# Latent attention: two-pass scores with the keys' parts in row halves, and inverse sums applied to the head outputs

**Profiler page.** The page is one execution under the profiler, slowest core; times in us unless marked ns, Lnnn a source line. Parts: engine busy times, 40 slices in busy tenths (PEclk is TensorE's granted clock), DMA queues, the critical chain, the costliest instruction groups (busy, mean ns, idle before and its releaser), DMA issues. The chain is left out here.

```text
span 2332.7 us, 42050 instructions
## 1 busy us (share of the span) xinstructions
PE 2080.3 (89%) x14854; PEld 1731.0 (74%) x14854; DVE 1752.0 (75%) x5180; ACT 749.6 (32%) x1431; POOL 429.0 (18%) x438
## 2 busy tenths in 40 slices
PE   5658999999999999999999996899899899889987
PEld 4447788888888889888888885666676666767675
DVE  5755887798788888888889885586685858676684
ACT  4434022112211222012211220454554545454452
POOL 4323133212331133113311331100000000000000
PEclk9877999999999999999999998999999999999999
DMA  5450000000000000000000001000000000000000
GB/s 162 165 180 12 8 7 13 13 7 7 13 13 9 8 10 13 13 7 7 13 13 7 7 10 64 18 2 27 0 27 0 27 16 11 27 0 27 0 19 10
DMA packets 51147, 57.97 MB, mean 25 GB/s; under 512 B 4001, under 2 KB 46241, under 8 KB 51105
## 3 DMA queue, kind: packets, MB, share of 16 engines
q1 hardware_dynamic: 48928, 53.23, 7.1%
q10 hardware_dynamic: 2176, 4.19, 0.5%
HBM read 40.64 MB, written 16.78 MB: 25 GB/s over the span
## 5 line engine op out<-in xcount | busy, mean ns | idle before, releaser
L740 PE MATMUL b_bank<-key_up,key_rows 128*128 128x256 f32 x2048 | 452.4, 380 | 0.0
L740 PEld LDWEIGHTS b_bank<-key_up,key_rows 128*128 128x128 f32 x2048 | 388.1, 191 | 58.0 <-issue 7.2
L731 PE MATMUL b_bank<-b_weigh_v,b_hot_u 128*128 128x64 f16 x4096 | 250.5, 252 | 53.3 <-DVE key_rows L944 51.0
L56 PE MATMUL b_bank<-b_x_hi,b_key_lo 128*128 128x256 f32 x1024 | 290.7, 284 | 0.0
L731 PEld LDWEIGHTS b_bank<-b_weigh_v,b_hot_u 128*128 128x128 f16 x4096 | 241.9, 127 | 61.0 <-DVE b_weigh_v L933 58.0
L57 PE MATMUL b_bank<-b_x_lo,b_key_hi 128*128 128x256 f32 x1024 | 285.9, 279 | 0.0
L58 PE MATMUL b_bank<-b_x_hi,b_key_hi 128*128 128x256 f32 x1024 | 285.5, 279 | 0.0
L805 ACT ACTIVATE key_rows<-b_bank 128x512 f32<-128x512 f32 x256 | 153.3, 599 | 289.6 <-PE b_bank L58 289.6
L1450 ACT ACTIVATE c_probs<-c_score,c_nmax 128x576 f32<-128x576 f32 x256 | 189.0, 740 | 175.4 <-DVE c_nmax L1562 171.1
L800 ACT ACTIVATE b_expo<-b_delta 128x64 f32<-128x64 f32 x32 | 8.2, 257 | 670.9 <-DVE b_coords L871 670.8
L1562 DVE TENSOR_REDUCE c_nmax<-c_score 128x1 f32<-128x576 f32 x256 | 188.0, 753 | 24.5 <-PE c_score L58 24.0
(11 more groups left out here) (220 smaller groups left out, 3759.6 us busy)
## 6 DMA issues: line engine op xcount, KB each, us to landing
a_xa<-in_x_dram SPq DMA_DIRECT2D x8, 512.0 KB, 3.5
a_xr<-in_x_dram SPq DMA_DIRECT2D x8, 512.0 KB, 4.8
key_rows<-in_L_ffn_key_in_dram SPq DMA_DIRECT2D x8, 512.0 KB, 4.8
key_up<-in_L_ffn_key_out_dram SPq DMA_DIRECT2D x8, 512.0 KB, 5.8
x_rows<-a_x SPq DMA_DIRECT2D x8, 512.0 KB, 3.5
x_norm_t<-a_xt ACTq DMA_DIRECT2D x8, 512.0 KB, 2.8
b_x_raw<-x_norm_t SPq DMA_DIRECT2D x16, 256.0 KB, 2.7
b_x_rows<-x_rows SPq DMA_DIRECT2D x16, 256.0 KB, 2.6
```

The source lines that it names most:

```text
L56: pe.matmul(out, w_lo, x_hi, start=start, stop=False)
L731: last = pe.matmul(o, hot_u[h][:, m, :], weigh_v[h][:, m, k, :, :], start=(k == 0), stop=(k == 1))
L740: last = pe.matmul(up_b[t][:, 0:D], gated[:, v, t * P:(t + 1) * P], key_up[:, v, :], start=(v == 0), stop=(v == NV - 1))
```

**Old kernel.**

| | before |
|---|---|
| median of 3 runs | 2332.93 us (2331.31 to 2334.82) |
| profiled execution, its own time | 2334.46 us |
| its span in the trace | 2332.7 us |
| PE busy over the span | 2080.3 us (89%) |
| DVE busy | 1752.0 us (75%) |
| ACT busy | 749.6 us (32%) |
| mean granted TensorE clock | 0.971 of full |

**Computes.**

```python
H, Dh = (8, 64)
scale = Dh ** (-0.5)
xn = layer_norm(x, ln_media_w, ln_media_b)        # the context, 64 rows per batch
zn = layer_norm(latents, ln_lat_w, ln_lat_b)      # the latents, 512 rows per batch
q = (zn @ Wq).reshape(b, Nz, H, Dh).transpose(0, 2, 1, 3)
kv_in = jnp.concatenate([xn, zn], axis=1)         # 576 keys per batch
k = (kv_in @ Wk).reshape(b, F, H, Dh).transpose(0, 2, 1, 3)
v = (kv_in @ Wv).reshape(b, F, H, Dh).transpose(0, 2, 1, 3)
sim = jnp.einsum('bhqd,bhfd->bhqf', q * scale, k)
alphas = jax.nn.softmax(sim, axis=-1)
out = jnp.einsum('bhqf,bhfd->bhqd', alphas, v)
...
return out @ Wout
# then x = x + that, and x = x + layernorm(x) @ (ternary weight * scale).T
```

**Modification.** Queries and keys of each head get all 128 rows: the keys' high part in the head's own half of the rows and the low part in the other half, the queries' high part in both halves and the low part in both halves. One pass with the queries' high part and one with the low part make the score. The second copy of the queries is made by DMA. Queries are now projected first, then keys, then values. The probabilities stay unnormalised; the sums of a pair of heads are transposed, inverted on DVE (8 x 128) and spread over rows by four matmuls, and DVE multiplies the pair's head output by them, where ACT copied it out before.

```diff
-                    last = three_pass(pe, score_v[k % 2][:, half, :], q_hi[e][:, c, cols], q_lo[e][:, c, cols],
-                                      k_hi[:, c, keys], k_lo[:, c, keys], True, True)
+                    o, keys = score_v[k % 2][:, half, :], k_parts[:, hh, half * F // 2:(half + 1) * F // 2]
+                    pe.matmul(o, q_parts[:, LO, hh, cols], keys, start=True, stop=False)
+                    last = pe.matmul(o, q_parts[:, HI, hh, cols], keys, start=False, stop=True)
...
+            def queries_twice(j):
+                for c in range(CH):
+                    sp.wait_ge(proj_dve.sem, proj_dve.at(j, c + 1))
+                    for e, on, other in halves:
+                        sp.dma_start(q_parts[other, :, 2 * c + e, :].bitcast(F32), q_parts[on, :, 2 * c + e, :].bitcast(F32)).then_inc(twice_in[c].sem, 16)
...
+            def turn_sums(j, c, more):
+                pe.wait_ge(exp_done.sem, exp_done.at(j, 2 * T * (c + 1)))
+                pe.wait_ge(inv_kept.sem, inv_kept.at(j, c + 1 - 1))
...
+                pe.transpose(sum_b[1][0:2 * T, 0:P], sums[:, 2 * T * c:2 * T * (c + 1)], ident[:, :]).then_inc(sums_turned.sem, 1)
+
+            def spread_inverses(j, c):
+                pe.wait_ge(inv_done.sem, inv_done.at(j, c + 1))
+                for t in range(T):
+                    last = pe.matmul(sum_b[1][:, t * P:(t + 1) * P], pair_of[:, t, :, :].rearrange("k e d -> k (e d)"), inv_rows[:, :],
+                                     start=True, stop=True)
+                last.then_inc(inv_spread.sem, 1)
...
                             for fc in slots[t]:
                                 turn_probs(j, hh - 1, fc)
+                            if hh % 2 == 0 and t == 1:
+                                turn_sums(j, hh // 2 - 1, more)
+                            if hh % 2 == 0 and t == 3:
+                                spread_inverses(j, hh // 2 - 1)
...
                 project(i + 1, 2, 5)
                 out_product(i, True)
-                project(i + 1, 6, 11)
+                project(i + 1, 6, 9)
                 ternary_rows(i)
-                project(i + 1, 12, 13)
+                project(i + 1, 10, 13)
                 ternary_product(i)
...
-                        last = act.activation(k_hi[:, u - 10, 0:N], o, ACT.Copy)
+                        last = act.activation(v_rows[:, u - 10, :], o, ACT.Copy)
...
+                        for e, on, _ in halves:
+                            last = act.activation(k_parts[on, 2 * (u - 6) + e, 0:N], o[on, :], ACT.Copy)
...
-                    else:
-                        last = dve.tensor_tensor(k_lo[:, u - 10, 0:N], o, k_hi[:, u - 10, 0:N].bitcast(F32), ALU.subtract)
+                        else:
+                            hh = 2 * (u - 6) + e
+                            last = dve.tensor_tensor(k_parts[other, hh, 0:N], o[on, :], k_parts[on, hh, 0:N].bitcast(F32), ALU.subtract)
...
-            def invert(j, k):
-
-                dve.wait_ge(exp_done.sem, exp_done.at(j, k + 1))
-                dve.reciprocal(inv[:, k:k + 1], sums[:, k:k + 1]).then_inc(inv_done.sem, 1)
-                dve.wait_ge(inv_done.sem, inv_done.at(j, k + 1))
-                p = probs[k // T % 2][:, k % T, :]
-                dve.tensor_scalar(p, p, inv[:, k:k + 1], None, ALU.mult).then_inc(norm_done.sem, 1)
+            def invert_sums(j, c):
+                dve.wait_ge(sums_turned.sem, sums_turned.at(j, c + 1))
+                dve.wait_ge(inv_spread.sem, inv_spread.at(j, c + 1 - 1))
+                dve.reciprocal(inv_rows[:, :], sum_b[1][0:2 * T, 0:P]).then_inc(inv_done.sem, 1)
+
+            def take_heads(j, c):
+                dve.wait_ge(av_done.sem, av_done.at(j, c + 1))
+                dve.wait_ge(inv_kept.sem, inv_kept.at(j, c + 1))
+                dve.tensor_tensor(heads[:, c, :], sum_b[0][:, :], inv_cols[:, :], ALU.mult).then_inc(heads_done.sem, 1)
...
-                        if t > 0 and hh < H:
-                            invert(j, k - 1)
+                        if t == 2 and hh > 0 and hh % 2 == 0:
+                            invert_sums(j, hh // 2 - 1)
+                        if t == 1 and hh in pair_turns:
+                            take_heads(j, pair_turns[hh])
                         if t == 1 and more and hh in pair_turns:
                             prepare(j + 1, chain, pair_turns[hh])
...
+                project(i + 1, 2, 5)
                 add_attention(i, chain, True)
-                project(i + 1, 8, 11)
+                project(i + 1, 8, 9)
                 split_rows(i)
-                project(i + 1, 12, 13)
                 finish(i)
```

More of the change, by code:

```diff
@@ L1018, in attend_latents @@
         ones = sb("c_ones", [P, P])
-        ctx_k_hi = sb("c_ctx_k_hi", [P, CH, B * S], F32R)
-        ctx_k_lo = sb("c_ctx_k_lo", [P, CH, B * S], F32R)
+        ctx_k = sb("c_ctx_k", [P, H, B * S], F32R)
         ctx_v = sb("c_ctx_v", [S, B, INNER])
         xz = sb("c_xz", [P, T, D])
-        xr = sb("c_xr", [P, T, D])
         z0 = sb("c_z0", [P, T, D])
@@ L1029, in attend_latents @@
         z_lo = sb("c_z_lo", [P, C, N], F32R)
[L1030 to L1034, removed]
+        q_parts = sb("c_q_parts", [P, 2, H, N], F32R)
+        k_parts = sb("c_k_parts", [P, H, F], F32R)
         v_rows = sb("c_v_rows", [P, T, INNER])
@@ L1044, in attend_latents @@
         sums = sb("c_sums", [P, H * T])
-        inv = sb("c_inv", [P, H * T])
+        pair_of = sb("c_pair_of", [2 * T, T, 2, DH])
+        inv_rows = sb("c_inv_rows", [2 * T, P])
+        inv_cols = sb("c_inv_cols", [P, N])
         stats = sb("c_stats", [P, T, 6])
@@ L1059, in attend_latents @@
         proj_done, proj_act, proj_dve = sig("c_proj", 14), sig("c_proj_act", 14), sig("c_proj_dve", 8)
-        vctx_done, kctx_done = sig("c_vctx", 1), sig("c_kctx", 2)
+        vctx_done, kctx_done = sig("c_vctx", 1), sig("c_kctx", 1)
         score_done, max_done, exp_done = sig("c_score", 32), sig("c_max", 32), sig("c_exp", 32, 2)
-        inv_done, norm_done = sig("c_inv", 32), sig("c_norm", 32)
+        sums_turned, inv_done = sig("c_sums_turned", CH), sig("c_inv", CH)
+        inv_spread, inv_kept = sig("c_inv_spread", CH, 1), sig("c_inv_kept", CH, 1)
+        twice_in = [sig(f"c_twice_in{c}", 32) for c in range(CH)]
         turned, ev_act, ev_dve = sig("c_turned", 40, 10), sig("c_ev_act", 24, 2), sig("c_ev_dve", 16, 2)
@@ L1068, in attend_latents @@
         SETUP_DVE, SETUP_ACT = 12 + CH, 7 + CH + B
-        dve_own, pool_own = sig("c_dve_own"), sig("c_pool_own")
+        halves = ((0, slice(0, 64), slice(64, 128)), (1, slice(64, 128), slice(0, 64)))
+        HI, LO = 0, 1
+        dve_own, pool_own, sel_made = sig("c_dve_own"), sig("c_pool_own"), sig("c_sel_made")
         block = own.enter_context(nc.Block())
@@ L1074, in attend_latents @@
                  "wv": probs_t[0][:, 0:2, :]}
-        ctx_rows, lin_rows = xr[:, :, :], x3[:, 0:2, :]
-        tern_rows, above, ctx_norm = [heads[:, a:b, :].rearrange("p a b -> p (a b)").rearrange("p (t d) -> p t d", d=D)
+        lin_rows = x3[:, 0:2, :]
+        tern_rows, above, ctx_rows = [heads[:, a:b, :].rearrange("p a b -> p (a b)").rearrange("p (t d) -> p t d", d=D)
                                       for a, b in ((0, 1), (1, 2), (2, 4))]
@@ L1117, in rows_through @@
             def rows_through(j):
-                sp.wait_ge(x3_done.sem, x3_done.at(j, 0))
-                sp.dma_start(xr[:, :, :], x2_dram[bass.ds(j * N, N), :].rearrange("(t p) d -> p t d", p=P)).then_inc(xr_in.sem, 16)
+                sp.wait_ge(kept.sem, kept.at(j, 0))
+                sp.dma_start(x3[:, :, :], x2_dram[bass.ds(j * N, N), :].rearrange("(t p) d -> p t d", p=P)).then_inc(xr_in.sem, 16)
+            def queries_twice(j):
[3 more added lines that the diff above has]
+                        sp.dma_start(q_parts[other, :, 2 * c + e, :].bitcast(F32), q_parts[on, :, 2 * c + e, :].bitcast(F32)).then_inc(twice_in[c].sem, 16)
             def store(j):
@@ L1127, in _ @@
             sp.wait_ge(s_dve.sem, SETUP_DVE)
+            queries_twice(0)
             with sp.Fori(0, B - 1) as i:
@@ L1130, in _ @@
                 load_z(i + 1)
+                queries_twice(i + 1)
                 store(i)
@@ L1139, in _ @@
             chain.link(pool.memset(ones[:, :], 1.0))
-            for s in (exp_done, turned, ev_act, ev_dve, av_done, heads_done, x3_done, f_lo, y_done, kept):
+            pool.memset(pair_of[:, :, :, :], 1.0).then_inc(sel_made.sem, 1)
+            pool.wait_ge(sel_made.sem, 1)
+            pool.affine_select(out=pair_of[:, :, :, :], in_=pair_of[:, :, :, :], compare_op=ALU.is_equal, fill=0.0,
+                               base=0, pattern=[[-1, T], [-T, 2], [0, DH]], channel_multiplier=1).then_inc(sel_made.sem, 1)
+            for s in (inv_spread, inv_kept, exp_done, turned, ev_act, ev_dve, av_done, heads_done, x3_done, f_lo, y_done, kept):
                 pool.sem_inc(s.sem, s.start)
@@ L1156, in _ @@
             rsqrt(first, var_z, rs_z, 0, 2, 1)
```

(103 more changed lines are left out.)

**Outcome.** The edit cost 1.2% of the run time.

The changed kernel takes 2360.23 us (median of 4 runs, 2359.75 to 2361.7) against 2332.48 us for the kernel before (median of 4): ratio 1.0119, 95% interval 1.0101 to 1.0136.

| | before | after |
|---|---|---|
| span of the profiled execution | 2332.7 us | 2358.7 us |
| PE busy | 2080.3 us | 2065.8 us |
| DVE busy | 1752.0 us | 1671.0 us |
| mean granted TensorE clock | 0.971 | 0.966 |

What follows compares the result with a forecast made beforehand. The prediction took TensorE, VectorE and ScalarE waiting for each other in fixed order as the bound. Per batch 6.4 - 1.9 = 4.5 us lost, 31 us over seven, with about 10 to 15 given back: 2350 us, range 2306 to 2368 us.

Steps and rivals of the forecast that it cites:

- The layer norm behind the weighing: Heads 3, 5 and 7: VectorE prepares only after the weighing's end; 6.7 us less 1.3 us, 5.4 us lost per batch.
- shorter scores: Heads 3, 5 and 7: two score passes instead of three take 1.3 us per batch off the layer norm's 6.7 us.
- The even heads: Even heads: added transpose and matmuls eat the 1.07 us that four tiles' shorter scores give; they stay near 7.0 us.
- about 1 us of matmuls: Even heads, TensorE: per pair a transpose and four float32 matmuls, estimated at 1 us, 32 us in all.
- Heads 0 and 1: First two heads of a batch: head 0 gains about 0.5 us, head 1 about 1.2 us.
- The tail: Before the ternary rows: TensorE has four units (5.5 us) instead of six while normalised rows take 7 us; 1 us lost.
- The setup and the last batch: Outside the seven batches: the last batch and the setup, without zeroing, give back about 10 to 15 us.
- The way to the other side: Whole kernel: looser handoffs, layer norm absorbed, 67 - 32 us of TensorE come through, 2298 us; chance of faster 0.25.
- The premise that no single engine bounds a head: Third part: bound by TensorE, VectorE and ScalarE waiting for each other in fixed order; heads 7.0 us, with weighing 10.9 us.

**Why the prediction was right, and where its sizes were off.**

The forecast was 2350 us, slower, and the time came out at 2360.23 us, slower for the reason that was given. The main cause: VectorE works through its list in order, and at heads 3, 5 and 7 the change put a multiplication that must wait for TensorE's 4.6 us weighing of the values ahead of the next batch's layer norm, which used to fill that time. With only these two swapped, the layer norm first, the kernel took 2316.74 us, 43.5 us less, which makes it faster than the kernel before; and in the kernel before, a single added wait that delays the layer norm in the same way made 2363.32 us out of 2333.31 us. Less busy time on both engines didn't help: VectorE's fell by 81 us while the kernel got slower.

The new normalisation has a second cost, the chain of turning, inverting and spreading the sums. Without it the kernel, which then leaves out the division by the sums, took 2317.61 us, 42.6 us less, about 9 us of it from a clock that was down more rarely. The gains of the change cover that cost: with the layer norm first and the chain still there, the kernel is as fast as with the old normalisation and the rest of the change (2316.74 and 2317.56 us). So the chain alone leaves the change a gain of 16.6 us; it takes the order to make it a loss.

Point by point, for one of the seven batches that prepare the next:

- The layer norm behind the weighing: 5.4 us were forecast for heads 3, 5 and 7, as 6.7 us of layer norm less 1.3 us for shorter scores. Measured: head 3 0.75 us; head 5 2.2 us where the clock stays full (13.0 to 13.1 us against 10.9, in the kernel without the inverses and in the kernel before with the layer norm late); from head 7 to the output product 0.13 us (27.19 against 27.06). Together 3.1 us. The kernel with the layer norm first splits this: its three stretches are 0.8, 0.8 and 0.85 us shorter than before, 2.4 us where 1.3 were forecast, and the late layer norm adds 1.5, 2.9 and 1.0 us to them, 5.4 us where 6.7 were forecast. Why 1.3 us of the layer norm cost nothing was not taken apart.
- Not foreseen: stretches of half TensorE clock. Head 5 takes 13.5 to 14.7 us and not 13.05, and in three batches head 6 takes 0.47 us more and the stretch behind head 7 1.58 us more. Summed over the seven batches that is 14.0 us, 2.0 us a batch. So 3.1 + 2.0 us stand where 5.4 were forecast, and the near agreement is partly luck.
- The even heads were to stay near 7.0 us, shorter scores paying for the inverses; they take 7.26 us, 0.25 us more at each of heads 2, 4 and 6. The chain's price is 1.26 us, found by leaving it out. The forecast had counted about 1 us of matmuls alone; VectorE's reciprocal, 0.94 us between two maxima, wasn't priced. How the 1.26 us divide between the two isn't shown.
- Heads 0 and 1 gain 0.4 and 1.43 us (0.5 and 1.2 forecast). Head 0's gain is there with the old normalisation too (5.05 us), head 1's is not (7.39 us, as before), so it comes from the scaling that is gone. The forecast names 0.5 and 1.2, 1.7 us, but takes off 1.9 us; by its own terms the seven batches would have lost 33 us and not 31.
- The tail loses 1.15 us (1.0 forecast): TensorE runs out of projections and waits 1.51 us for the normalised rows.
- Together 3.1 + 2.0 + 0.75 + 1.15 - 0.4 - 1.43 = 5.2 us a batch where 4.5 were forecast and 5.1 measured. Over seven batches that is 35.6 us where 31 were forecast, 4.6 us more. The setup and the last batch give back 9.6 us, where 10 to 15 were forecast and about 14 are in the 2350 us: 4 us more. The two are most of the 10 us between forecast and time. Some of the setup's part may be chance: the three variants of the changed kernel start the third part at 1493.8, 1498.9 and 1499.0 us, the changed one at 1497.8.
- The way to the other side, 67 us of passes less 32 us of added matmuls coming through as 2298 us, didn't come even with the layer norm back in its place: 2316.74 us, a gain of 16.6 us. The premise that no single engine bounds a head holds only in part. With the old normalisation VectorE does: with three passes or with two an even head takes 6.99 us, and in the two-pass one VectorE is busy for 6.40 us of it and TensorE for 5.19 us. In the changed kernel's 7.26 us the busy times are 6.12 us (TensorE), 5.51 us (VectorE) and 5.57 us (ScalarE); no engine fills the head, and they wait for each other.

**What to carry to other kernels.**

When an engine takes over an instruction that waits for a long piece of another engine's work, ask what it does in its own order behind it: independent work belongs ahead of the wait, since a swap of two blocks was worth 43.5 us here and the whole change, with that order mended, only 16.6. Price the handoffs of each stage, and look for a stage in which one engine is busy nearly throughout: there, less work on another engine gains nothing. Busy time over the whole span decides neither. Look in the last iteration, where part of the work is missing, for the time that a stage would have without it (10.1 us against 11.7 and 14.7 us).

**What the runs showed of the hardware that was not expected.**

Where TensorE paused more, its clock was down for a while. The granted clock in stretches of the changed kernel around its 3.17 us pause at head 5 of batch 2 (columns: stretch, its length, then busy us and instructions of PE, PEld, DVE, ACT and POOL, the clock, DMA share, GB/s):

```profile
1760.00:1763.00 3.00, 0.00 (x0) 0.00 (x0) 2.81 (x12) 0.07 (x1) 0.30 (x2) 1.00 0.00 0
...
1764.00:1765.00 1.00, 1.00 (x6) 0.98 (x5) 0.39 (x1) 1.00 (x3) 0.00 (x0) 0.50 0.00 0
1765.00:1766.00 1.00, 1.00 (x7) 0.76 (x6) 0.36 (x1) 0.62 (x2) 0.00 (x0) 0.50 0.00 0
1766.00:1767.00 1.00, 1.00 (x6) 1.00 (x5) 0.68 (x1) 0.72 (x3) 0.00 (x0) 0.50 0.00 0
...
1768.00:1770.00 2.00, 1.81 (x16) 1.52 (x14) 1.51 (x4) 1.93 (x5) 0.00 (x0) 1.00 0.00 0
```

TensorE stands still for 3 us, comes back, and then runs at half its full clock, that is at the 1.2 and not the 2.4 GHz level: score passes start 0.24 us apart instead of 0.13. In steps of 1 us from 1500 to 2300 us, the kernel before shows no such stretch, the changed one ten, each of which costs TensorE 1.7 us of full-speed work. The fall doesn't always follow the pause at once: in batch 1 the clock is down at head 5's start (1644 us), before that head's own pause, with heads 3 and 4 and their shorter pauses behind it (1.75 us the longest); in the kernel with the layer norm first it falls at head 1, behind pauses of 1.31 and 0.98 us between the tiles of head 0 and ahead of head 1. It isn't the main cause either, as the kernel with the layer norm first is 43.5 us faster with eight such stretches of its own (15.4 us of lost full-speed work against 17.0 us). What exactly lets it fall these runs don't show. The Trainium skill, page "TensorE: Matmul & The Clock Gate", section "What's actually happening", says that the half-rate state is the default and that activity releases it; the two levels and the recovery agree with this trace.

A reciprocal of 8 x 128 elements takes VectorE 0.94 us, while one of 128 x 1 took 0.155 us: (0.94 - 0.155) / 127 is 6 ns for each further element of a row, where a copy of 512 a row takes 0.68 us, 1.3 ns each. The 6 ns are an estimate that takes no account of the different number of rows and of where the operands stand. Turning the sums made the operation cheap in count and dear in length: 32 x 0.936 = 30.0 us stand for the 39.6 us of 256 small ones. The Trainium skill, page "VectorE: DVE Perf Modes", section "First, the fixed hardware budget", says that the reciprocal is an iterative divide with a repeat count of 8; the trace shows it to be several times a copy's price, though not eight times.
